# One bank more for the attention scores, clips moved ahead of the exponentials, and three engines reordered

## The edit

The scores of the fourth head go into `b7` beside the others (`S_sb` now holds four heads in order), all in one group, and ScalarE copies that head by itself. The clip to plus and minus 32 is done once, from PSUM, ahead of the exponentials. The gate's clamp is done on `g` from PSUM and drops ScalarE's copy of it. The two scans of a pair become one over 512 elements, with a zero in `carry` at the seam. The four rope products become one. The cast of the chosen experts' numbers goes to ScalarE. In onT the gate is multiplied first and `rs` second. Several blocks of ScalarE and TensorE change places.

```diff
@@ GpSimd
                 b = i - 4
+                    need(pool, "s3_copied", b)
                     need(pool, "s_copied", b)
-                    causal(S_sb, "s_masked", slice(0, 2))
+                    causal(S_sb[:].rearrange("p h (n t) -> p (h n) t", t=T)[:, :, 0:P]).then_inc(S["s_masked"], 1)
@@ ScalarE, order of iteration(i) after the change (+ new place or new block)
   hT (i-3)
+  wkexp (i-4): need clip_rdy;  activation(wkT, r0[:, 0:2, :], Exp)
+  s3 (i-4):    need s_mm;      copy(S_sb[:, 3, 0:T + P], b7[:, 0:T + P]) -> s3_copied
   h2T (i-7)
   pexp (i-5)
+  wvexp (i-4): activation(wvT, r0[:, 2:4, :], Exp)
   sq (i-6)
   h3 (i-7)
+  wk_tok (i-4), s_copied (i-4, now S_sb[:, 0:3, 0:T + P]), v (i-4)
   rsln, rs (i-6)                       (stood ahead of wk_tok)
   lnz, r0 (i-4)
+  lT (i-3)                             (stood after xrow)
   sq3, rs3, sig, xrow
+  code (i-8): copy(xrow[.., CODE + 1:CODE + 3], topi[.., 0:2]) -> code_rdy
   rs2, A_sb
+  eg (i-3): need g_rdy; activation(eg, g_sb, Exp, scale=-1.0)
-  g_sb copy and eg from b3; wkexp from b4; wvexp from b5
@@ VectorE
-                b = i - 4
-                if live(b):
-                    need(dve, "wkexp_rdy", b)
-                    clip(wkT[:, b % 2, :, :]).then_inc(S["wkclip_rdy"], 1)
...
-                    for pair in range(2):
-                        last = nc.vector.tensor_tensor_scan(z[:, b % 2, pair, :], ones[:], wkT[:, b % 2, pair, :], 0.0, ALU.mult, ALU.add)
+                    need(dve, "wkexp_rdy", b)
+                    running_sums(z[:, b % 2, 0:2, :], wkT[:, b % 2, :, :]).then_inc(S["zk_rdy"], 1)
...
-                    clip(wvT[:, b % 4, :, :]).then_inc(S["clip_rdy"], 1)
...
                 b = i - 6
+                    need(dve, "sq_rdy", b)
+                    need(dve, "gate_rdy", b)
+                    nc.vector.tensor_tensor(onT1[:], b7[:, 0:T], gate[:, b % 4, :], ALU.mult).then_inc(S["t1_rdy"], 1)
+                b = i - 4
+                    need(dve, "wvexp_rdy", b)
+                    running_sums(z[:, b % 2, 2:4, :], wvT[:, b % 4, :, :]).then_inc(S["zv_rdy"], 1)
+                b = i - 6
+                    need(dve, "t1_rdy", b)
                     need(dve, "rs_rdy", b)
-                    nc.vector.tensor_tensor(onT1[:], b7[:, 0:T], rs[:], ALU.mult).then_inc(S["t1_rdy"], 1)
+                    nc.vector.tensor_tensor(onT[:, b % 2, :], onT1[:], rs[:], ALU.mult).then_inc(S["on_rdy"], 1)
...
                     need(dve, "qk_mm", b)
-                    for n, bank in ((0, b4), (2, b5)):
-                        nc.vector.tensor_tensor(rot[:, b % 2, n, :], bank[:, 0:T], cosT[:], ALU.mult)
-                        last = nc.vector.tensor_tensor(rot[:, b % 2, n + 1, :], bank[:, T:2 * T], sinT[:], ALU.mult)
-                    last.then_inc(S["ropemul_rdy"], 1)
+                    nc.vector.tensor_tensor(rot[:, b % 2].rearrange("p (n two) t -> p n two t", two=2), w_ps[:].rearrange("p n (two t) -> p n two t", two=2),
+                                            cs[:].unsqueeze(1).broadcast_to([P, 2, 2, T]), ALU.mult).then_inc(S["ropemul_rdy"], 1)
...
-                    nc.vector.tensor_scalar(eg[:, b % 2, :], eg[:, b % 2, :], 1e18, 0.0, ALU.min, ALU.max).then_inc(S["egc_rdy"], 1)
...  after the sums of x1, before the product z * r0
+                b = i - 3
+                    need(dve, "lT_rdy", b)
+                    need(dve, "gate_rdy", b - 2)
+                    nc.vector.tensor_scalar(g_sb[:, b % 2, :], b3[:, 0:T], GATE_MIN, None, ALU.max).then_inc(S["g_rdy"], 1)
...  after choose, before the maxima
+                b = i - 3
+                    need(dve, "skv_mm", b)
+                    nc.vector.tensor_scalar(r0[:], w_ps[:].rearrange("p n (c t) -> p (n c) t", c=2), CLAMP, -CLAMP, ALU.min, ALU.max).then_inc(S["clip_rdy"], 1)
@@ TensorE
-                b = i - 4
-                    need(pe, "s_mm012", b)
-                    causal_rest(scores(b)).then_inc(S["s_mm"], 1)
                 h3 (i-7)
-                mean square, ms_mm (i-6)
                 wkT_tp (i-4): needs wkexp_rdy (was wkclip_rdy), h3_rdy b - 3
                 qk (i-3)
                 v (i-4)
+                mean square, ms_mm (i-6): needs sq_rdy, ssq_rdy
                 rank (i-8)
+                glt (i-3)                (stood after out_mm)
                 pT_tp (i-5), out_mm (i-6), read (i-5), lg_mm (i-4), skv_mm (i-3), lgtok_tp (i-4), xT_tp (i-2)
                 scores (i-3), all four heads:
+                    need(pe, "lg2_rdy", b - 1)
+                    scores(b).then_inc(S["s_mm"], 1)
                 xn2T_tp (i-6)
                 oT_mm (i-5):
                     need(pe, "a_masked", b)
                     need(pe, "v_rdy", b)
+                    need(pe, "s3_copied", b + 2)
@@ the helper
+            def running_sums(dst, w):
+                flat = [t.rearrange("p c t -> p (c t)") for t in (dst, carry[:], w)]
+                return nc.vector.tensor_tensor_scan(*flat, 0.0, ALU.mult, ALU.add)
```

More of the change, by code:

```diff
@@ L28 @@
 CLAMP = 32.0
+GATE_MIN = -41.0
 TAIL = 21
@@ L64, in build @@
         sa_ps = ctx.enter_context(nc.psum_tensor("sa_ps", [P, 3, 512], F32))
-        banks = [sa_ps[:, i, :] for i in range(3)] + [ctx.enter_context(nc.psum_tensor(f"bank{i}", [P, 512], F32))[:] for i in range(3, 8)]
+        bank3 = ctx.enter_context(nc.psum_tensor("bank3", [P, 512], F32))
+        w_ps = ctx.enter_context(nc.psum_tensor("w_ps", [P, 2, 512], F32))
+        bank6, bank7 = [ctx.enter_context(nc.psum_tensor(f"bank{i}", [P, 512], F32)) for i in (6, 7)]
+        banks = [sa_ps[:, i, :] for i in range(3)] + [bank3[:], w_ps[:, 0, :], w_ps[:, 1, :], bank6[:], bank7[:]]
         b3, b4, b5, b6, b7 = banks[3:]
@@ L72, in build @@
         low2 = sb("low2", [P, 4, P])
-        cosT, sinT = sb("cosT", [P, T]), sb("sinT", [P, T])
+        cs = sb("cs", [P, 2, T])
         ident = sb("ident", [P, P])
         headmean = sb("headmean", [P, P])
-        ones = sb("ones", [P, T])
+        carry = sb("carry", [P, 2, T])
         halves = sb("halves", [P, 2])
@@ L148, in build @@
         lg2 = sb("lg2", [P, 2, 2, T])
-        S_sb = sb("S_sb", [P, 3, 512])
+        S_sb = sb("S_sb", [P, H, 2 * T])
         mx, psum = sb("mx", [P, 2, 2 * H]), sb("psum", [P, 2, 2 * H])
@@ L284, in _ @@
                     sp.dma_start(dv[:, :, half, :], sv[:, :, 1 - half, :]).then_inc(S["ld_qk"], 16)
-            for dst, name in ((Wv, "Wv"), (Wg, "Wg"), (Wo, "Wo"), (cosT, "cosT"), (sinT, "sinT"), (routw, "router_w")):
+            for dst, name in ((Wv, "Wv"), (Wg, "Wg"), (Wo, "Wo"), (cs[:, 0, :], "cosT"), (cs[:, 1, :], "sinT"), (routw, "router_w")):
                 sp.dma_start(dst[:], inp[name]).then_inc(S["ld_w"], 16)
@@ L391, in scatter, with causal @@
                                              xrow[:, tile, :], None).then_inc(S["xs_early" if batch < 2 * EARLY else "xs_late"], 16)
[L393 to L399, removed]
+            def causal(blocks):
+                return nc.gpsimd.affine_select(out=blocks, in_=blocks, compare_op=ALU.is_ge, fill=0.0, base=0,
+                                               pattern=[[0, n] for n in blocks.shape[1:-1]] + [[1, P]], channel_multiplier=-1)
             pool.wait_ge(S["set_pool"], 6)
@@ L440, in iteration @@
                     need_group(pool, "slot_rdy", b)
+                    need_group(pool, "code_rdy", b)
                     scatter(b, 0)
@@ L467, in iteration @@
                     need(pool, "a_copied", b)
-                    causal(A_sb, "a_masked", slice(0, 3, 2))
+                    d = A_sb[:].rearrange("p n (b t) -> p n b t", t=P)
+                    causal(d[:, :, 0:3:2, :])
+                    causal(d[:, 0:3:2, 3, :]).then_inc(S["a_masked"], 1)
                 b = i - 1
@@ L586, in _, with code @@
                               inp[bias].unsqueeze(0).rearrange("o (a c) -> o a c", a=2)).then_inc(S["low2_ld"], 16)
+            def code(batch):
+                tiles = group_tiles(group_ending(batch))
+                need_group(act, "oh_rdy", batch)
+                nc.scalar.copy(xrow[:, tiles, CODE + 1:CODE + 3], topi[:, tiles, 0:2]).then_inc(S["code_rdy"], 1)
             def iteration(i):
@@ L594, in iteration @@
                     nc.scalar.activation(hT[:, b % 2, :], b3[:, 0:T], ACT.Identity, bias=saT[:, b:b + 1], scale=caT[:, b:b + 1]).then_inc(S["hT_rdy"], 1)
+                b = i - 4
+                if live(b):
+                    need(act, "clip_rdy", b)
+                    nc.scalar.activation(wkT[:, b % 2, :, :], r0[:, 0:2, :], ACT.Exp).then_inc(S["wkexp_rdy"], 1)
+                b = i - 4
+                if live(b):
+                    need(act, "s_mm", b)
+                    nc.scalar.copy(S_sb[:, 3, 0:T + P], b7[:, 0:T + P]).then_inc(S["s3_copied"], 1)
                 b = i - 7
@@ L604, in iteration @@
                     nc.scalar.activation(lgs[:, b % 2, :, :], lgs[:, b % 2, :, :], ACT.Exp).then_inc(S["pexp_rdy"], 1)
+                b = i - 4
```

(115 more changed lines are left out.)

45 lines of the change are left out of this document (7 added, 38 removed).

## What the kernel has to compute

```python
h = layernorm(x) * (1 + ca) + sa
q, k, v, g = rope(h @ Wq), rope(h @ Wk), h @ Wv, h @ Wg
sk = clip(h @ sk_w1 @ sk_w2 + sk_b2, -32, 32)
sv = clip(h @ sv_w1 @ sv_w2 + sv_b2, -32, 32)
wk = exp(sk); zk = cumsum(wk, time)
S = where(mask, einsum('bhtd,bhsd->bhts', q, k), 0)
logits = einsum('bhts,bhsm->bhtm', S, wk) * scale / zk
p = softmax(logits)
wv = exp(sv); zv = cumsum(wv, time)
A = where(mask, einsum('bhtm,bhsm->bhts', p / zv, wv), 0)
o = einsum('bhts,bhsd->bhtd', A, v)
on = o * rsqrt(mean(o * o) + eps) * gnorm_w
x = x + ga * ((on * g * sigmoid(g)) @ Wo)
# then layernorm, router, top 2 of 8 experts, two products with gelu between, combine
```

## The kernel as it stood

| | |
|---|---|
| median of 3 runs | 479.19 us (478.39 to 479.98) |
| span of the profiled execution | 474.6 us |
| TensorE busy | 417.9 us (88%) |
| VectorE busy | 389.2 us (82%) |
| ScalarE busy | 312.6 us (66%) |
| GpSimd busy | 320.4 us (68%) |

### One profiled run, no edit

One profiled execution on the slowest core, in us unless ns is written; L12 is line 12 of the kernel. 1 busy time (PEld: TensorE's weight loads), 2 busy tenths in 40 slices (PEclk: granted clock), 3 DMA queues, 4 the chain that ended last, 5 costly groups with the idle time before them and its releaser, 6 DMA issues.

```text
span 474.6 us, 11540 instructions
## 1 busy us (share of the span) xinstructions
PE 417.9 (88%) x3298; PEld 349.1 (74%) x3298; DVE 389.2 (82%) x1111; ACT 312.6 (66%) x813; POOL 320.4 (68%) x388
## 2 busy tenths in 40 slices
PE   3598999999989989899899756899999999999990
PEld 1276777767667677677667544799999999999990
DVE  2669899999999999999999885577877678786485
ACT  1067779877877787697688545575555555555484
POOL 4576865579879979789686455277786566666532
PEclk9999999999999999999999769799999999999996
DMA  6971000000000000000000050327443222227244
GB/s 155 224 190 24 19 18 1 17 1 25 25 7 20 25 13 14 25 18 14 19 25 13 18 197 30 70 75 258 117 107 96 71 71 71 67 71 262 91 152 116
DMA packets 33933, 33.66 MB, mean 71 GB/s; under 512 B 7036, under 2 KB 27680, under 8 KB 33744
## 3 DMA queue, kind: packets, MB, share of 16 engines
q1 hardware_dynamic: 27600, 22.39, 17.5%
q0 software_dynamic: 4320, 9.22, 5.8%
q10 hardware_dynamic: 1952, 1.32, 1.1%
HBM read 20.43 MB, written 12.48 MB: 69 GB/s over the span
## 4 chain that ended last, share of the span: by engine, by line
PE 51%; DVE 32%; ACT 7%; issue 4%; POOL 3%; DMA 0%; ACTq 0%; DVEq 0%; POOLq 0%
PE sa_ps L1607 14%; PE sa_ps L1617 7%; PE bank L1617 7%; PE bank L1598 3%; PE bank L1540 2%; PE sa_ps L1382 2%; DVE z L1125 2%; PE bank L1529 2%; DVE rz L1135 2%; DVE z L1044 2%; DVE wkT L889 2%; DVE mx L1165 2%; PE bank L1457 2%; PE bank L1458 2%; DVE z L1061 1%
## 5 line engine op out<-in xcount | busy, mean ns | idle before, releaser
L731 ACT ACTIVATE work<-sa_ps,work 128x128 f32<-128x128 f32 x284 | 81.1, 369 | 59.5 <-PE sa_ps L1607 59.5
L484 POOL DMA_INDIRECT y_dram<-work,idxr x71 | 71.5, 1007 | 41.5 <-DVE idxr L1192 31.1
L390 POOL DMA_INDIRECT xe_dram<-xrow,slot x64 | 72.1, 1127 | 23.3 <-issue 14.2
L1607 PE MATMUL sa_ps<-work 128*128 128x128 f32 x568 | 78.5, 282 | 0.0
L1607 PEld LDWEIGHTS sa_ps<-work 128*128 128x128 f32 x568 | 69.9, 194 | 0.2 <-DVE work L1199 0.2
L1617 PE MATMUL sa_ps<-w2s,work 128*128 x288 | 38.3, 276 | 0.6 <-DVE work L1225 0.6
L1617 PE MATMUL bank<-w2s,work 128*128 x280 | 37.1, 275 | 0.0
L1617 PEld LDWEIGHTS sa_ps<-w2s,work 128*128 128x128 f32 x288 | 35.1, 192 | 0.8 <-issue 0.8
L1617 PEld LDWEIGHTS bank<-w2s,work 128*128 128x128 f32 x280 | 34.1, 192 | 0.0
L397 POOL TENSOR_SCALAR_AFFINE_SELECT A_sb<-A_sb 128x768 f32<-128x768 f32 (+1 forms) x32 | 20.0, 649 | 19.5 <-ACT A_sb L699 19.4
L1540 PE MATMUL bank<-lT,low 128*128 128x256 f32 x128 | 31.9, 392 | 1.3 <-ACT lT L687 0.6
(11 more groups left out here) (286 smaller groups left out, 1106.6 us busy)
## 6 DMA issues: line engine op xcount, KB each, us to landing
work<-xe_dram SPq DMA_DIRECT2D x71, 69.5 KB
work<-in_w SPq DMA_DIRECT2D x1, 2048.0 KB, 9.9
outf<-outf_dram SPq DMA_DIRECT2D x1, 2048.0 KB, 10.1
xrow<-y_dram SPq DMA_DIRECT2D x4, 512.0 KB, 6.5
out<-x_sb SPq DMA_DIRECT2D x7, 256.0 KB, 2.3
y_dram<-work,idxr POOLq DMA_INDIRECT x71, 2.4
modb<-mod_dram SPq DMA_DIRECT2D x16, 64.0 KB, 2.9
xe_dram<-xrow,slot POOLq DMA_INDIRECT x64
```

Source lines behind the costliest of these rows:

```text
L390: nc.gpsimd.indirect_dma_start(xe_dram, bass.IndirectOffsetOnAxis(slot[:, 4 * batch + column:4 * batch + column + 1], 0), xrow[:, tile, :] ...
L484: nc.gpsimd.indirect_dma_start(y_dram, bass.IndirectOffsetOnAxis(idxr[:, n % RING["scat"]:n % RING["scat"] + 1], 0), y[:, n % RING["scat"] ...
L731: last = nc.scalar.activation(hid[:, n % 2, c, :], up_bank[n % 2][:, c * P:(c + 1) * P], ACT.Gelu, bias=w1c[:, n % 3, FF + c:FF + c + 1])
L1607: last = mm(up_bank[n % 2][:, c * P:(c + 1) * P], w1c[:, n % 3, c * P:(c + 1) * P], xgT[:, n % 3, :], start=True, stop=True)
```

## Measured

The kernel now needs 13.2% more time.

| | before | after |
|---|---|---|
| median | 479.39 us (478.39 to 479.98, 4 runs) | 542.66 us (540.47 to 543.32, 4 runs) |
| ratio | 1 | 1.1319, 95% interval 1.1283 to 1.1355 |
| span of the profiled execution | 474.6 us | 540.6 us |
| VectorE busy | 389.2 us | 378.1 us |
| mean granted clock of TensorE | 0.969 | 0.915 |

A forecast was written before the change was run, and what follows sets the result against it. VectorE set the attention stage's pace before; the new order's chain then lengthens passes to a mean of 18.7 us against 16.8, some 14 passes costing about 26 us, expert stage unchanged: 479 becomes 505 us, range 478 to 522.

The forecast's parts named there:

- VectorE, with less work, would wait for rs at the output's product: Attention stage: VectorE, out of work at about 7 us, waits in onT; rope starts at 10.7 where it started at 8.5.
- The clip ahead of the exponential: Attention stage: clip ends about 1.9 us after the logits; ScalarE waits, then exponential 0.6 and fourth head's copy 0.5: 3.1.
- A pass becomes 1.7 us longer, one with a choice of experts 2.3: Attention loop: pass from 16.0 to 17.7 us, with choice from about 17.5 to 19.8; mean 18.7 against 16.8.
- A cast of 0.8 us every second batch goes to ScalarE: a gain: Attention stage: counted among the work VectorE loses, about 1.4 us per batch in all.
- All durations at full clock: Attention chain: step times such as 2.8 us from transposes to the values' product taken from [rows 2]; no clock term.
- the forecast chain: Attention pass from logits' end: clip 1.9, ScalarE to 5.6, transposes and products 8.4, mean square, ln, exp 10.3, rope 10.7.
- The rival, that the lighter work wins 1.4 us a pass: Attention stage: onT waits overlap VectorE's backlog, its work sets the pass, 1.4 us times 14 saved, 460 us; faster 0.23.

## Looking back

### Why the prediction had the direction and missed the size

The main cause: the change put three things late in queues that run in order (ScalarE's cast of the chosen experts' numbers, TensorE's mean square, and VectorE's clip, which the exponential now needs), and each delays the next pass. Undone step by step on the changed kernel they account for all of the 63.3 us: with the mean square back in front of the transposes and the cast moved forward, 542.7 became 500.6 us; with the clips back behind the exponentials as well, 478.5 us, the time of before (ratio 0.9976, interval 0.9939 to 1.0013). The clips were put back only after the other two, so their 22.1 us are a value beside those two moves. All other parts of the change stay in that last kernel and together cost nothing.

- *VectorE, with less work, would wait for rs at the output's product, because the mean square now comes after the q, k and v products.* Right. The trace has 67.4 us of this wait, and in an early pass the product starts 10.2 us after the logits' end where 10.3 was forecast. With that block alone put back the kernel took 526.7 us, 15.9 less.
- *The clip ahead of the exponential puts VectorE's queue in front of ScalarE's and TensorE's.* Right: worth 22.1 us (500.6 to 478.5). Putting the clip only ahead of the choice of experts brought nothing (501.5 us), since the exponential of p waits behind the choice too. The forecast had the passes with a choice longer, and they were the slowest left (20.6 us against 17.0).
- *A pass becomes 1.7 us longer, one with a choice of experts 2.3.* Right for the early passes, 17.0 us where 15.0 and 15.4 stood, and too little for the passes with a choice. With the cast alone moved forward, a later pass without a choice took 16.8 us (forecast 17.7), but one with a choice 23.1 (forecast 19.8): in such passes TensorE's transposes, q, k and v products took 3.8 to 5.2 us, in part or wholly at the low clock, where the forecast had 2.8.
- *A cast of 0.8 us every second batch goes to ScalarE: a gain.* This is the step that failed. The forecast counted the cast as work removed and did not follow who waits for it. It takes 0.18 us on ScalarE, but near the end of the pass, and GpSimd has the scatter that needs it in front of the sums for q and k and the mask of A. GpSimd stood there up to 8.65 us, of which it would have waited about 4 for the slots in any case (4.30 us with the cast moved forward; in the pass of the 8.65 the slots were ready 4.7 us before the scatter began), and the next pass's outputs' product came 6.8 us after the end of the logits instead of 2.7 (174.28 less 167.44; in the trace of before 147.58 less 144.93). With the cast alone moved forward the kernel took 514.1 us: 28.6 of the 63.3 us, the largest part. Without that step the forecast of 505 us would have been 9 us too low. The Trainium skill, "PSUM — Partial Sum Buffer", section "Engine vs sequencer instructions", says that the queues of ScalarE, VectorE and GpSimd are strict first in, first out; the trace agrees: the sums for k and q had their input at 162.2 us, the end of rope, and stood behind the scatter until 167.7 and 169.6.
- *All durations at full clock.* This failed too. TensorE's granted clock was 1.00 in this stage before (93 to 253 us) and 0.87 from 93 to 285 us after (between the levels of 2.4 and 1.2 GHz), after stretches in which the engine waited. A pair of q or k products took 1.06 us instead of 0.59. From the transposes of wk to the end of the v product, a piece of the forecast chain in which TensorE works without a gap, it took 2.8 us in every pass before up to 253 us and 3.7 to 5.2 us in ten passes after (108 to 316 us), 14.7 us more in all. With ten unused products added in one gap of every second pass, the clock in that stretch was 0.91 and the time 6.2 us shorter, in one run, which does not clear the spread of runs. The Trainium skill, "TensorE: Matmul & The Clock Gate", section "What's actually happening", says that the gate follows how busy the engine has been; these two stretches agree. How much of the 63.3 us is clock was not separated further: with each of the three moves the clock rose too, so the sizes of the moves hold what the clock gave back.
- *The rival, that the lighter work wins 1.4 us a pass.* Not seen even with the orders repaired, and with the clips at their old place: VectorE was busy 9.3 us less in 160 us, but waited for the transposes of p (7.4 us) and the ranks (3.9 us). The 1.4 us were too much as well: over the whole execution the changed kernel's VectorE was busy 11.1 us less (389.2 to 378.1), 0.7 us for each of 16 batches. Which chain then sets the pass was not tested; TensorE waited 9.7 us for ScalarE's square there and 4.9 us in the kernel before.

### What to carry to other kernels

When an operation moves to another engine, follow its consumer, not its duration: ask where it lands in the new engine's queue, what waits for it in order, and what stands behind that wait. When, as here before the change, one engine sets the pace, busy 96% of the time, and another is at 93%, taking work off it may gain nothing, as it did here (9.3 us less of VectorE's work in 160, the same time); reorder only after writing that chain out for one whole pass. Any wait that this puts on TensorE may be paid a second time in its clock.

### What the runs showed of the hardware

- Work added to TensorE's gaps raised its granted clock: ten unused products of 128 columns in every second pass, 0.87 to 0.91 in the stage. The time went from 542.7 to 536.5 us in one run.
- A gain can be cancelled by the clock: with the clip moved ahead of the choice of experts, TensorE's q and k products began 1.4 us earlier and ended at the same time, because three of their four pairs were granted half the clock (1.06 instead of 0.59 us).
- The cast of 8 numbers a partition from uint32 to float32 took ScalarE 0.18 to 0.21 us. On VectorE, in the kernel before, it took 0.17 us in one pass, and 0.83 us in the next three, where it began during GpSimd's mask of A and ended just after it. By these rows most of the 0.8 us that the change was to save was waiting:

```profile
96.36 0.17 DVE L917 CAST xrow<-topi 128x8 f32<-128x8 uint32 x1
...
162.30 1.24 POOL L397 TENSOR_SCALAR_AFFINE_SELECT A_sb<-A_sb 128x768 f32<-128x768 f32 x2
...
162.89 0.83 DVE L917 CAST xrow<-topi 128x8 f32<-128x8 uint32 x1
```
